# A graph layer on one core: opening, projection, attention masks and barriers rearranged, and four tile pairs' roots refined by GpSimd

## The chip, the core and the metric

The kernel runs on one core of a Trainium2 chip. The metric is the device time of one execution in microseconds (us); the time before is the median of three. The engines are TensorE (PE; its weight loads, PEld, overlap the products), VectorE (DVE), ScalarE (ACT), GpSimd (POOL) and SyncE (SP, which issues DMAs). Each runs its own instruction list in order and waits on semaphores for the others.

## The reference, cut to what matters

A layer over N = 1250 nodes of D = 512 features and 40000 edges: a graph attention network of two layers (8 heads each), beside a ReLU attention without softmax over all nodes, then a small mixture of experts.

```
xn  = layernorm(x)
h1  = relu(gat(xn, edges, W1, att_src1, att_dst1))          # first graph layer
gnn = log_softmax(gat(h1, edges, W2, att_src2, att_dst2))   # second graph layer
q, k, v = xn @ w_qkv, per head
mix = (layernorm(relu(q @ k.T * SCALE) @ v) * gamma + beta) @ w_out + b_out
x1  = x + gnn + mix
out = x1 + experts(layernorm(x1))

gat: h = x @ W; a_src = h . att_src; a_dst = h . att_dst      # per node and head
     weight of an edge = softmax over the edges into dst of leaky_relu(a_src[src] + a_dst[dst])
```

## The kernel before, in words

Nodes are cut into T = 10 tiles of R = 125, which work in U = 5 pairs. The stages are functions, each with one `nc.Block` in which every engine has a program of its own; the order of the work is the order in which each program is written out, with semaphores between them. A block ends with a barrier of all engines. `Semaphores.start_over` (lines 48 to 51) then clears the stage's semaphores and holds a second barrier; it is called five times, between the stages.

`constants` (637) is a small block at the head: GpSimd fills two 128x128 tiles and makes identities of them, `ident` in float32 and `identb` in bfloat16, with which PE transposes.

`project` (170) is the first stage. Its opening: ACT's queue loads tiles 0 and 1 of x, each in two pieces (`by_rows`, 73), and then the weights; SP's queue loads the edges' two lists in four pieces, later x tiles, and stores the logits' rows; GpSimd's loads small vectors and, later, the second layer's vectors and W2. DVE takes a pair's mean and variance (`stats`, 305), makes 1/sqrt of the variance by an integer guess and three Newton rounds of four instructions (`root_guess`, 153; `newton`, 161) and subtracts and scales (`normalise`, 315). PE transposes the two halves of a pair (`turn`, 511) into the one PSUM bank `p_xT`, and ACT copies each out (443). PE then runs 50 slots, SEGS = 10 for each pair: products for q and k, for the first layer's h, for v, and a row of logits (`row`), which ACT copies (`keep_row`). In between, from slot 7 on, PE counts edges as products of one-hot matrices: DVE builds these in 32 batches (`onehots`, lines 360 to 364), PE multiplies them (585), ACT and DVE unpack the counts into CT, a matrix of edge counts in uint16. DVE's order is written out (407 to 424): batches, and after every tenth batch plus 3 a pair's `stats`, plus 5 its `normalise`; after the batches the last `unpack`, `verify` (a tally of the counts), and `second_attention` (395), in which DVE multiplies eight blocks of W2 by two attention vectors and sums over each head (402, 403). PE ends the stage by transposing the rows of logits into columns (633), which ACT copies (506). `general_path` (651) is a guarded fallback that does not run with these edges; it reads a flag.

`attend` (733) is the ReLU attention, with the masks of the graph attention beside it. PE runs 100 units, in 50 doubles: scores of q and k (1046), and two units later their product with v (1060); ACT applies ReLU (913) and copies heads out (896). For each of the ten tiles a mask is made: DVE clips the counts of tile t to 0 or 1 (`clip`, 952), PE transposes them in two halves (`mask_T`, 1106, at doubles MASK_AT[t] and the next one, MASK_AT = 0, 6, 10, 13, 17, 20, 24, 27, 31, 34), and DVE turns each half into 0 or -BIG (`mask_part`, 954, instruction 958), at heads 5 and 7 of the tile before. The two halves share a PSUM bank, so PE's transposes of a half wait for the copy of the one before. SP stores masks for the second layer. DVE then looks for the largest score of each tile and head under the mask (`see`, line 971: two instructions a head, 80 in all). GpSimd folds the weights of the output product (853 to 878), and refines the roots of the attention's layernorm with `newton`, in this stage already. PE's last products for weights (1067, 1073) wait for `centre` on DVE (929). ACT takes the logarithm of the counts late (906), from a tile `tiny`, which GpSimd fills.

The stages behind, `gat_sums` (1133, called twice), `second_scores` (1358), `second_layer` (1470) and `residual_and_ffn` (1675), are touched only at their barriers.

The few lines that set the order around the change, of `project` and of `Semaphores`:

```
    def start_over(self):
        self.nc.clear_and_free_semaphores(self.held)
        self.nc.all_engine_barrier()
        self.held = []
...
            def normalise(u):
                root_guess(dve, link, rstd[:, :], var_eps[:, :], mv[:, :, 1])
                newton(dve, link, rstd[:, :], var_eps[:, :], scratch[:, :])
...
            unpack(cnt.SUPERS - 1)
            verify()
            second_attention()
```

Of the kernel before, what the change touches and what calls it, by code (L numbers as in the profile page):

```python
# [16 lines left out]
ALU = mybir.AluOpType  # L17
# [3 lines left out]
R = 125  # L21
# [11 lines left out]
class Semaphores:  # L33


    def __init__(self, nc):
        self.nc, self.held = nc, []
# [132 lines left out]
def project(nc, s, cnt, src, dst, x, w1, wqkv, att_src1, att_dst1, w2, att_src2, att_dst2, arena, arena2, WQKV, QK, V, CT, ident,  # L170
            adcol, w2att, h1_dram, rows_dram):
# [11 lines left out]
    FIRST_COUNT = 7  # L183
    BUFS = 3
    ROWS = 3
    RW = [min(128, ET - 128 * r) for r in range(ROWS)]
    with ExitStack() as ctx:
# [48 lines left out]
        p_xT, p_v = ps("p_xT", [128, BANK]), ps("p_v", [R, BANK])  # L236
# [15 lines left out]
        h1_stored = [sem(f"h1_stored{i}") for i in range(2)]  # L252
        block = ctx.enter_context(nc.Block())
# [3 lines left out]
        def _(sp):  # L257
            for j, a in enumerate((src, dst)):
# [20 lines left out]
        def _(pool):  # L279
            link = Chain(pool, pool_chain)  # L280
            with nc.allow_non_contiguous_dma(reason="small attention vectors, once"):
# [15 lines left out]
            for q in range(K2 // 2):  # L297
                if q >= 2:
                    pool.wait_ge(w2_used, q - 1)
                pool.dma_start(W2[q % 2], w2_rows[q]).then_inc(w2_loaded[q % 2], 16)  # L300

        @block.vector
        def _(dve):
            link = Chain(dve, vec_chain)

            def stats(u):
# [88 lines left out]
            def second_attention():  # L395

                dve.wait_ge(att2_loaded, 32)
                for k in range(K2):
                    if k % 2 == 0:
                        dve.wait_ge(w2_loaded[k // 2 % 2], 16 * (k // 4 + 1))  # L400
                    for j in range(2):
                        link(dve.tensor_tensor(prod, W2[k // 2 % 2][:, k % 2, :], att2[:, j, :], ALU.mult))
                        link(dve.tensor_reduce(w2att[:, k, j * H:(j + 1) * H], prod.rearrange("p (h c) -> p h c", h=H), AX, ALU.add))
                    if k % 2:
                        dve.sem_inc(w2_used, 1)
# [7 lines left out]
            for b in range(cnt.BATCHES):  # L413
                onehots(b)
# [1668 lines left out]
```

## Time and profile before

| what | value |
| --- | --- |
| three runs | 1110.18, 1110.58, 1112.17 us |
| median | 1110.58 us |
| the profiled execution | 1113.88 us, its span 1112.2 us |
| mean granted clock of PE | 0.954 |
| busy | PE 1013.6 us (91%), DVE 856.1 (77%), ACT 481.0 (43%), POOL 203.1 (18%) |

Stages, in the span's time: `project` from 0 to 258, `general_path` to 261, `attend` to 492, the first `gat_sums` to 692, `second_scores` to 718, `second_layer` to 835, the second `gat_sums` to 1030, the rest to the end. A row of a timeline has its start, its duration, engine, line, operation, output and inputs, and in brackets how long the engine had stood idle and what released it; "xN" is the number of instructions drawn together. A granted clock of 1 is 2.4 GHz, 0.5 is 1.2 GHz; a mean between them is a stretch with both. "L571" would be line 571 of the kernel.

### The profile page before, as it was taken

The page shows a single profiled execution, that of the slowest core. Times are in us where ns is not written, and L with a number is a line of the kernel's source. Part 1 is how long each engine was busy: PE and PEld are TensorE (multiplying, and loading weights), DVE is VectorE, ACT ScalarE, POOL GpSimd, SP SyncE. Part 2 cuts the span into 40 slices and gives each one's busy share as a digit, 9 for nine tenths or more (in the row PEclk, how much of TensorE's full clock was granted, in tenths as well). Part 3 has the DMA queues.
Part 4 walks back from the last instruction along what each step waited for, and adds up shares of the span by engine and source line. Part 5 has one row for each costly group of instructions (what it writes and reads, how often), then busy time and mean ns, then how long its engine had stood idle before and what let it go on. Part 6 is the DMA issues. An engine that isn't in the chain of part 4 may idle for free. (4 is left out here: it accounts for less than half of the span.)

```text
span 1112.2 us, 17948 instructions
## 1 busy us (share of the span) xinstructions
PE 1013.6 (91%) x6765; PEld 764.3 (69%) x6765; DVE 856.1 (77%) x1248; ACT 481.0 (43%) x761; POOL 203.1 (18%) x282
## 2 busy tenths in 40 slices
PE   4999899996998899958999998899977999999797
PEld 3766566654565666638999998544437999999463
DVE  3738667356579999559999991499999999994845
ACT  1212212313344355854757674311105666665542
POOL 1000000001234824331111210001001121120041
PEclk9999999997999899988999999899997999999889
DMA  7210101025244101339999992455537999994002
GB/s 237 76 38 23 54 19 38 20 75 198 86 128 139 47 26 42 115 81 220 218 226 222 212 220 42 128 174 157 133 100 186 217 200 194 214 249 99 1 1 92
DMA packets 44269, 137.63 MB, mean 124 GB/s; under 512 B 7182, under 2 KB 12734, under 8 KB 41402
## 3 DMA queue, kind: packets, MB, share of 16 engines
q0 software_dynamic: 15728, 62.57, 27.5%
q1 hardware_dynamic: 25530, 68.47, 19.7%
q10 hardware_dynamic: 2948, 5.76, 1.6%
q8 instruction: 38, 0.62, 0.2%
q14 instruction: 25, 0.20, 0.1%
HBM read 65.77 MB, written 19.81 MB: 77 GB/s over the span
## 5 line engine op out<-in xcount | busy, mean ns | idle before, releaser
L1330 PE MATMUL p_sums<-h,work 125*125 x1400 | 160.1, 277 | 3.9 <-ACT work L1287 3.9
L1330 PEld LDWEIGHTS p_sums<-h,work 125*125 125x125 f32 x1400 | 158.8, 191 | 4.4 <-issue 4.4
L1330 PE MATMUL p_sums<-h,counts_then_work 125*125 x1400 | 157.3, 274 | 1.1 <-ACT counts_then_work L1287 1.1
L1330 PEld LDWEIGHTS p_sums<-h,counts_then_work 125*125 125x125 f32 x1400 | 155.9, 188 | 1.3 <-issue 1.3
L913 ACT ACTIVATE relu_scores<-p_scores 125x500 f32<-125x500 f32 x200 | 103.2, 593 | 112.9 <-PE p_scores L1046 112.9
L1287 ACT ACTIVATE counts_then_work<-counts_then_work,a_src_times_slope 125x1250 f32<-125x1250 f32 x80 | 106.7, 1336 | 69.3 <-DMA counts_then_work<-weights_then_logs 36.9
L1287 ACT ACTIVATE work<-work,a_src_times_slope 125x1250 f32<-125x1250 f32 x80 | 104.7, 1334 | 51.3 <-DVE work L1236 38.3
L1231 DVE SCALAR_TENSOR_TENSOR work<-weights_then_shift_rows,a_src_times_rest 128x1250 f32<-128x1250 f32 x80 | 118.6, 1516 | 5.6 <-POOLq L46 5.4
L1231 DVE SCALAR_TENSOR_TENSOR counts_then_work<-weights_then_shift_rows,a_src_times_rest 128x1250 f32<-128x1250 f32 x80 | 118.6, 1513 | 0.3
L1046 PE MATMUL p_scores<-qk 64*125 64x250 f32 x800 | 100.9, 392 | 10.4 <-PEq L50 9.9
L1046 PEld LDWEIGHTS p_scores<-qk 64*125 64x125 f32 x800 | 73.9, 188 | 34.7 <-issue 24.7
L1060 PE MATMUL p_heads<-relu_scores,v 125*64 125x250 f32 x800 | 97.2, 386 | 0.0
L1600 DVE CUSTOM_DVE_ANT_0 see_junk<-counts_then_work,masks_then_mix_rows 125x1250 bf16<-125x1250 f32 x56 | 77.9, 1461 | 0.3 <-DVE shift_columns L1467 0.3
L1060 PEld LDWEIGHTS p_heads<-relu_scores,v 125*64 125x64 f32 x800 | 53.6, 138 | 32.1 <-ACT relu_scores L913 9.2
L529 PE MATMUL p_qk<-weights_then_logs,weights_x 128*128 128x250 f32 x320 | 73.6, 384 | 1.6 <-ACT weights_then_logs L443 1.4
L1278 POOL DMA_DIRECT2D counts_then_work<-weights_then_logs x48 | 41.8, 870 | 177.8 <-DVE counts_then_work L1231 177.8
L539 PE MATMUL p_h<-weights_then_logs 128*125 128x512 f32 x160 | 72.7, 599 | 0.0
L971 DVE CUSTOM_DVE_ANT_0 see_junk<-weights_then_logs 125x1250 bf16<-125x1250 f32 x40 | 64.4, 1611 | 7.6 <-DVE weights_then_logs L958 5.5
L1236 DVE TENSOR_TENSOR work<-work,weights_then_logs 125x1250 f32<-125x1250 f32 x48 | 69.9, 1455 | 0.0
L529 PEld LDWEIGHTS p_qk<-weights_then_logs,weights_x 128*128 128x128 f32 x320 | 60.6, 194 | 9.6 <-ACT weights_then_logs L443 2.5
L971 DVE CUSTOM_DVE_ANT_0 weights_then_logs<-weights_then_logs 125x1250 bf16<-125x1250 f32 x40 | 60.9, 1523 | 3.4 <-DVE counts_then_work L947 2.0
L1278 POOL DMA_DIRECT2D work<-weights_then_logs x32 | 28.0, 874 | 149.3 <-DVE work L1231 149.3
(278 smaller groups left out, 1370.7 us busy)
## 6 DMA issues: line engine op xcount, KB each, us to landing
counts_then_work<-weights_then_logs POOLq DMA_DIRECT2D x48, 625.0 KB, 8.7
weights_then_shift_rows<-shift_rows SPq DMA_DIRECT2D x16, 1250.0 KB, 7.3
work<-weights_then_logs POOLq DMA_DIRECT2D x32, 625.0 KB, 8.7
weights_then_logs<-a_src_rows SPq DMA_DIRECT2D x8, 625.0 KB, 9.1
h_rows<-weights_then_logs SPq DMA_DIRECT2D x10, 451.5 KB
counts_then_work<-a_src_rows SPq DMA_DIRECT2D x7, 625.0 KB, 5.4
h<-h_rows SPq DMA_DIRECT2D x3, 1128.8 KB
weights_x<-in_L_mix_w_qkv ACTq DMA_DIRECT2D x3, 1024.0 KB, 12.2
```

Of the source, the lines that this page charges most:

```text
L529: last = pe.matmul(p_qk[r % 2][:, m % 2 * P2:(m % 2 + 1) * P2], WQKV[:, k, m * 128:(m + 1) * 128], xT[u % 2][:, k, :], start=k == 0, stop= ...
L539: last = pe.matmul(p_h1[n][:, :], xT[u % 2][:, k, i * R:(i + 1) * R], W1[:, k, n * BANK:(n + 1) * BANK], start=k == 0, stop=k == KC - 1)
L913: act.activation(at[n % RING][:, e, :, :].rearrange("p j r -> p (j r)"), p_s[n % 2 * 2 + e][:, 0:2 * P2], ACT.Relu, scale=SCALE).then_inc( ...
L971: dve.tensor_tensor_reduce(out=junk[n % 2], in0=a_src[:, h, :], in1=mk[t % 2], scale=1.0, scalar=-3.0e38, op0=ALU.add, op1=ALU.max, accum_ ...
L1046: last = pe.matmul(p_s[n % 2 * 2 + e][:, j * P2:(j + 1) * P2], QK[e * C:(e + 1) * C, M // 2 + p, (2 * jj + j) * R:(2 * jj + j + 1) * R], Q ...
L1060: last = pe.matmul(p_o[q % 2][e * C:(e + 1) * C, 0:P2], V[:, 2 * jj + j, (2 * p + e) * C:(2 * p + e + 1) * C], at[n % RING][:, e, j, :], s ...
L1231: dve.scalar_tensor_tensor(p[j], rows[i][:, 0, :], as8[:, j, ds(h, 1)], rows[i][:, 1, :], ALU.add, ALU.max)\
L1236: dve.tensor_tensor(p[j][0:R, :], p[j][0:R, :], logs[0:R, j, :], ALU.add).then_inc(logits, 1)
L1278: pool.dma_start(p[j], logs[:, j, :], accum_op=ALU.add).then_inc(added[j], 16)
L1287: act.activation(p[j][0:R, :], p[j][0:R, :], ACT.Exp, bias=as2[:, j, ds(h, 1)]).then_inc(weights, 1)
L1330: last = pe.matmul(p_o[i][d // PB][0:R, d % PB * OW:(d % PB + 1) * OW], p[j][0:R, d * R:(d + 1) * R], values, start=j == 0 and d % PB == 0 ...
L1600: dve.tensor_tensor_reduce(out=junk[n % 2][:, :], in0=row, in1=masks[t], scale=1.0, scalar=-3.0e38, op0=ALU.add, op1=ALU.max, accum_out=pe ...
```

## The change

- `constants` goes; its six instructions stand at the head of GpSimd's program in `project`, and PE waits for them before its first transpose.
- Tile 1 of x is loaded by SP, ahead of the edges; ACT loads tile 0 alone.
- The transposes of tile 1 go into the bank `p_v`, without a wait for ACT, right after those of tile 0 and ahead of the edges'.
- For the second to fifth pair the root's guess follows the statistics, and GpSimd does the Newton rounds: `roots((1,))` before its loads for the second layer, (2, 3) after the second load of W2, (4,) after the third. DVE waits for `root_done` in `normalise`.
- `second_attention` does one block of W2 a call: two calls after batch 13, three after batch 23, three after the last `unpack`, before `verify`.
- The last pair's row product and its copy move from the tenth to the eighth slot of the pair, and the transposes of the rows into columns follow PE's last v.
- The mask copies (`mask_part`) move from DVE to ACT: one activation (Identity, scale BIG, bias -BIG), after the ReLU of an odd unit. `see` waits for the mask of its tile. GpSimd fills `tiny` and `minus_big` ahead of its loads.
- `start_over` no longer clears, and holds no barrier; GpSimd clears the old semaphores at the head of the next stage (`clear_old`).

```diff
-        self.nc.clear_and_free_semaphores(self.held)
-        self.nc.all_engine_barrier()
-        self.held = []
+        assert not self.old
+        self.old, self.held = self.held, []
+
+    def clear_old(self):
+        if self.old:
+            self.nc.clear_and_free_semaphores(self.old)
+        self.old = []
...
+    SECOND_AT = (13, 13, 23, 23, 23, cnt.BATCHES, cnt.BATCHES, cnt.BATCHES)
...
+            by_rows(sp, x_loaded, xs[1][:, :], x[R:2 * R, :])
...
+            pool.memset(ident[:, :], 0.0).then_inc(zeros_ready, 1)
+            pool.memset(identb[:, :], 0.0).then_inc(zeros_ready, 1)
+            pool.wait_ge(zeros_ready, 2)
+            for m in (ident, identb):
+                pool.affine_select(out=m[:, :], in_=m[:, :], compare_op=ALU.not_equal, fill=1.0, base=0,
+                                   pattern=[[-1, 128]], channel_multiplier=1).then_inc(ident_ready, 1)
...
+            def roots(of):
+                for u in of:
+                    pool.wait_ge(root_guessed, u)
+                    newton(pool, link, rstd[:, :], var_eps[:, :], scratch[:, :])
+                    pool.sem_inc(root_done, 1)
+
+            pool.wait_ge(ident_ready, 2)
             pool.wait_ge(att_loaded, 16 * 2)
+            roots((1,))
             pool.wait_ge(oh_ready, 1)
...
                 pool.dma_start(W2[q % 2], w2_rows[q]).then_inc(w2_loaded[q % 2], 16)
+                if q == 1:
+                    roots((2, 3))
+                if q == 2:
+                    roots((4,))
...
+                if u:
+                    root_guess(dve, link, rstd[:, :], var_eps[:, :], mv[:, :, 1])
+                    dve.sem_inc(root_guessed, 1)
 
             def normalise(u):
-                root_guess(dve, link, rstd[:, :], var_eps[:, :], mv[:, :, 1])
-                newton(dve, link, rstd[:, :], var_eps[:, :], scratch[:, :])
+                if u:
+                    dve.wait_ge(root_done, u)
+                else:
+                    root_guess(dve, link, rstd[:, :], var_eps[:, :], mv[:, :, 1])
+                    newton(dve, link, rstd[:, :], var_eps[:, :], scratch[:, :])
...
+            def second_attention(k):
+                if k == 0:
+                    dve.wait_ge(att2_loaded, 32)
+                if k % 2 == 0:
+                    dve.wait_ge(w2_loaded[k // 2 % 2], 16 * (k // 4 + 1))
+                for j in range(2):
+                    link(dve.tensor_tensor(prod, W2[k // 2 % 2][:, k % 2, :], att2[:, j, :], ALU.mult))
+                    link(dve.tensor_reduce(w2att[:, k, j * H:(j + 1) * H], prod.rearrange("p (h c) -> p h c", h=H), AX, ALU.add))
+                if k % 2:
+                    dve.sem_inc(w2_used, 1)
...
+                for k in range(K2):
+                    if SECOND_AT[k] == b:
+                        second_attention(k)
...
+            for k in range(K2):
+                if SECOND_AT[k] >= cnt.BATCHES:
+                    second_attention(k)
             verify()
...
-            for i in range(2):
-                by_rows(act, x_loaded, xs[i][:, :], x[i * R:(i + 1) * R, :])
+            by_rows(act, x_loaded, xs[0][:, :], x[0:R, :])
...
+                    if u < U - 1:
+                        keep_row(u)
...
-                if t:
+                if t > 1:
                     pe.wait_ge(xT_out, t)
+                to = p_v if t == 1 else p_xT
                 for k in range(KC):
-                    last = pe.transpose(p_xT[:, k * R:(k + 1) * R], xn[t % 2][:, k * 128:(k + 1) * 128], ident[0:R, 0:R])
+                    last = pe.transpose(to[:, k * R:(k + 1) * R], xn[t % 2][:, k * 128:(k + 1) * 128], ident[0:R, 0:R])
...
+            def columns():
+                pe.wait_ge(row_out, U)
+                for t in range(T):
+                    last = pe.transpose(p_xT[0:R, t * 2 * H:(t + 1) * 2 * H], rows[:, t * R:(t + 1) * R], ident[0:2 * H, 0:2 * H])
+                last.then_inc(col_done, 1)
+
+            pe.wait_ge(ident_ready, 2)
             turn(0)
+            turn(1)
...
+                    if u < U - 1:
+                        row(u)
...
+            link(pool.memset(tiny[:, :], 1.0e-30))
+            link(pool.memset(minus_big[:, :], -BIG))
+            pool.sem_inc(tiny_ready, 1)
...
+            def mask_part(t, half):
+                act.wait_ge(mask_T_done, 2 * t + half + 1)
+                if t == 0 and half == 0:
+                    act.wait_ge(tiny_ready, 1)
+                if half == 0 and t >= 2:
+                    act.wait_ge(mask_stored[t % 2], 32 * (t // 2))
+                    act.wait_ge(see_done, (t - 1) * H)
+                act.activation(mk[t % 2][:, half * HALF * R:(half + 1) * HALF * R].rearrange("p (t r) -> p t r", r=R),
+                               p_mb[:, 0:HALF * RS].rearrange("p (t r) -> p t r", r=RS)[:, :, 0:R], ACT.Identity, scale=BIG,
+                               bias=minus_big[:, 0:1]).then_inc(mask_ready if half else mask_half, 1)
...
+                if n % 2:
+                    for t in range(T):
+                        for half in range(2):
+                            if 2 * (MASK_AT[t] + half) + 1 == n:
+                                mask_part(t, half)
...
+                if h == 0:
+                    dve.wait_ge(mask_ready, t + 1)
```

## Rows read from the trace of the kernel before

**Rows 1.** Windows: us, then busy PE, PEld, DVE, ACT, POOL; clock, DMA, GB/s.

```profile
19.66:251.15 231.49, 225.38 (x1097) 147.06 (x1097) 143.65 (x274) 51.67 (x82) 3.96 (x6) 0.99 0.16 47
251.15:261.04 9.89, 0.00 (x0) 0.00 (x0) 6.40 (x10) 0.30 (x1) 0.00 (x0) 0.53 0.00 0
261.04:492.19 231.15, 215.50 (x1760) 143.14 (x1760) 171.87 (x266) 120.67 (x232) 95.40 (x141) 0.97 0.29 96
133.00:143.70 10.70, 6.93 (x20) 3.50 (x20) 10.56 (x16) 2.98 (x3) 0.00 (x0) 0.68 0.17 48
356.00:372.00 16.00, 9.93 (x62) 6.20 (x62) 15.18 (x21) 3.68 (x8) 11.40 (x16) 0.79 0.30 83
```

**Rows 2.** Timeline, opening.

```profile
0.80 0.20 POOL L642 MEMSET ident<- 128x128 f32 x1 [0.29 <-POOLq L2074]
...
2.39 0.46 ACTq L75 DMA_DIRECT2D x_in<-in_x  x1
...
3.97 0.42 ACTq L76 DMA_DIRECT2D x_in<-in_x  x1
...
9.17 1.29 DVE L309 BATCH_NORM_STATS2 ln_stat<-x_in 125x6 f32<-125x512 f32 x2 [9.17 <-DMA x_in<-in_x]
...
19.66 0.79 PE L529 MATMUL p_qk<-weights_then_logs,weights_x 128*128 128x250 f32 x1 [0.68 <-ACT weights_then_logs L443]
```

**Rows 3.** Timeline, DVE in the fourth tile pair.

```profile
120.44 1.29 DVE L309 BATCH_NORM_STATS2 ln_stat<-x_in 125x6 f32<-125x512 f32 x2 [11.98 <-DMA x_in<-in_x]
...
127.07 0.16 DVE L156 TENSOR_SCALAR ln_var_eps<-ln_mean_var 125x2 f32<-125x2 f32 x1
...
130.05 1.00 DVE L321 TENSOR_SCALAR xn<-x_in,ln_mean_var,ln_rstd 125x512 f32<-125x512 f32 x2
```

**Rows 4.** Waits of PE, 0 to 262 us: total, times, longest (us).

```profile
PE p_counts L585 <- DVE onehot_d L364: 4.7, 3, 3.8
...
PE p_xT L633 <- ACT weights_then_shift_rows L464: 0.5, 1, 0.5
```

**Rows 5.** Timeline, the projection's end.

```profile
251.19 0.30 ACT L506 ACTIVATE att_columns<-p_xT 125x160 f32<-125x160 f32 x1 [1.35 <-PE p_xT L633]
...
257.29 0.69 DVE L403 TENSOR_REDUCE w_att<-weights_then_shift_rows 128x8 f32<-128x512 f32 x1
```

**Rows 6.** Groups, 261 to 492 us: busy us, mean ns | idle before, releasers.

```profile
L913 ACT ACTIVATE relu_scores<-p_scores 125x500 f32<-125x500 f32 x200 | 103.2, 593 | 112.9 <-PE p_scores L1046 112.9
...
L1106 PE MATMUL p_mask<-ident_bf,weights_then_logs 125*125 125x125 bf16 x100 | 10.4, 239 | 10.5 <-DVEq L961 7.2 <-DVE weights_then_logs L952 3.3
L958 DVE TENSOR_SCALAR weights_then_logs<-p_mask 125x625 bf16<-125x625 bf16 x20 | 9.6, 482 | 19.9 <-PE p_mask L1106 19.6 <-DVE mix_rstd L158 0.2
...
L1073 PE MATMUL p_mix_out<-weights_x,mix_heads_T 128*125 128x512 f32 x8 | 3.7, 605 | 1.1 <-DVE weights_x L929 1.1
...
L906 ACT ACT_TABLE_LOAD x1 | 1.3, 1283 | 0.0
```

**Rows 7.** Timeline, GpSimd's root steps in the attention.

```profile
378.40 0.19 POOL L165 TENSOR_TENSOR mix_scratch<-mix_scratch,mix_var_eps 125x1 f32<-125x1 f32 x1
378.68 0.19 POOL L166 TENSOR_SCALAR mix_scratch<-mix_scratch 125x1 f32<-125x1 f32 x1
...
423.69 1.29 POOL L166 TENSOR_SCALAR mix_scratch<-mix_scratch 125x1 f32<-125x1 f32 x1
```

**Rows 8.** Timeline, two more idle times of DVE in the projection.

```profile
171.66 0.69 DVE L309 BATCH_NORM_STATS2 ln_stat<-x_in 125x6 f32<-125x512 f32 x1 [10.33 <-DMA x_in<-in_x]
...
222.95 0.16 DVE L386 TENSOR_REDUCE tally<-found 125x1 f32<-125x5 f32 x1 [13.16 <-ACT counts_then_work L474]
```

**Rows 9.** Lines 49 and 50: duration ns min/median/max, first and last start us.

```profile
L49 POOLq EVENT_SEMAPHORE_RANGE_CLEAR  x5: 69/196/399, 258.5 to 835.4; - x5
...
L50 SPq EVENT_SEMAPHORE  x5: 17/17/17, 259.0 to 835.8; - x5
```

**Rows 10.** Timeline, attention, PE's wait for a clip.

```profile
359.44 0.33 PE L1106 MATMUL p_mask<-ident_bf,weights_then_logs 125*125 125x125 bf16 x2 [3.27 <-DVE weights_then_logs L952]
```

More of the change, by code:

```diff
@@ L234, in project @@
         tally, onec, wrong = sb("tally", [R, 2]), sb("ones_column", [R, 1]), sb("wrong", [1, 4])
-        p_xT, p_v = ps("p_xT", [128, BANK]), ps("p_v", [R, BANK])
+        p_xT, p_v = ps("p_xT", [128, BANK]), ps("p_v", [128, BANK])
         p_h1 = [ps(f"p_h1{i}", [R, BANK]) for i in range(2)]
@@ L252, in project @@
         h1_stored = [sem(f"h1_stored{i}") for i in range(2)]
+        zeros_ready, ident_ready, root_guessed, root_done = (sem(n) for n in ("zeros_ready", "ident_ready", "root_guessed", "root_done"))
+        s.sems.clear_old()
         block = ctx.enter_context(nc.Block())
@@ L393, in verify @@
                 link(dve.tensor_copy(cnt.wrong_i[:, :], wrong[:, 2:3]))
[L395 to L405, printed above, removed]
+            def second_attention(k):
[8 more added lines that the diff above has]
+                    dve.sem_inc(w2_used, 1)
             stats(0)
@@ L442, in keep_xT @@
                     act.wait_ge(row_done, u - 1)
-                act.activation(xT[u % 2][:, :, i * R:(i + 1) * R], p_xT[:, 0:KC * R].rearrange("p (k r) -> p k r", k=KC),
+                act.activation(xT[u % 2][:, :, i * R:(i + 1) * R], (p_v if t == 1 else p_xT)[:, 0:KC * R].rearrange("p (k r) -> p k r", k=KC),
                                ACT.Copy).then_inc(xT_out, 1)
@@ L459, in keep_v @@
                 act.wait_ge(v_done, t + 1)
-                act.activation(V[:, t, :], p_v[:, :], ACT.Copy).then_inc(v_out, 1)
+                act.activation(V[:, t, :], p_v[0:R, :], ACT.Copy).then_inc(v_out, 1)
             def keep_row(u):
@@ L492, in _ @@
                     keep_v(2 * u + 1)
+                    if u < U - 1:
+                        keep_row(u)
+                if u == U - 1 and g == 7:
                     keep_row(u)
@@ L548, in v @@
                 for k in range(KC):
-                    last = pe.matmul(p_v[:, :], xT[u % 2][:, k, i * R:(i + 1) * R], WQKV[:, k, 2 * D:3 * D],
+                    last = pe.matmul(p_v[0:R, :], xT[u % 2][:, k, i * R:(i + 1) * R], WQKV[:, k, 2 * D:3 * D],
                                      start=k == 0, stop=k == KC - 1)
@@ L595, in _ @@
                 last.then_inc(edges_T, 1)
-            turn(1)
             for slot in range(SEGS * U):
@@ L610, in _ @@
                     v(2 * u + 1)
+                    if u < U - 1:
+                        row(u)
+                    else:
+                        columns()
+                if u == U - 1 and g == 7:
                     row(u)
@@ L630, in _ @@
                     pe.matmul(p_cnt[1][0:1, 0:2], onec[:, :], tally[:, :], start=True, stop=True).then_inc(tally_done, 1)
-            pe.wait_ge(row_out, U)
-            for t in range(T):
-                last = pe.transpose(p_xT[0:R, t * 2 * H:(t + 1) * 2 * H], rows[:, t * R:(t + 1) * R], ident[0:2 * H, 0:2 * H])
-            last.then_inc(col_done, 1)
-def constants(nc, s, ident, identb):
-    zeros_ready, ident_ready = s.sems.new("zeros_ready"), s.sems.new("ident_ready")
-    with nc.Block() as block:
-        @block.gpsimd
-        def _(pool):
-            pool.memset(ident[:, :], 0.0).then_inc(zeros_ready, 1)
-            pool.memset(identb[:, :], 0.0).then_inc(zeros_ready, 1)
-            pool.wait_ge(zeros_ready, 2)
-            for m in (ident, identb):
-                pool.affine_select(out=m[:, :], in_=m[:, :], compare_op=ALU.not_equal, fill=1.0, base=0,
-                                   pattern=[[-1, 128]], channel_multiplier=1).then_inc(ident_ready, 1)
-            pool.wait_ge(ident_ready, 2)
 def general_path(nc, s, cnt, CT):
@@ L670, in general_path @@
         s.sems.begin_at(1, used, out)
+        s.sems.clear_old()
         block = ctx.enter_context(nc.Block())
@@ L791, in attend @@
         nm, cols = sb("neg_max_1", [R, T, H]), sb("shift_columns_1", [R, T, H, 2])
-        rows, tiny = shift_rows[1][0:2 * H, 0, :], sb("tiny", [R, 1])
+        rows, tiny, minus_big = shift_rows[1][0:2 * H, 0, :], sb("tiny", [R, 1]), sb("minus_big", [R, 1])
         p_s = [ps(f"p_scores{i}", [R, BANK]) for i in range(4)]
@@ L1010, in _ @@
             clip(0)
-            for half in range(2):
-                mask_part(0, half)
             for t in range(T):
```

26 lines of the change are left out of this document (8 added, 18 removed).

## The prediction

> **What bounds the kernel now.** I read three views in this order. The windows by stage: from 19.66 to 251.15 us PE is busy 225.4 of 231.5 us, from 261.04 to 492.19 us 215.5 of 231.2, so in projection and attention PE sets the pace, and a microsecond is worth something where PE stands idle or starts later than it could. Between them lie 9.89 us with no matmul at all and 6.4 us of DVE work [rows 1]. The timelines say what PE stands for: in the opening for a chain x load, DVE layernorm, transposes [rows 2], in the fourth tile pair [rows 3] and twice more for DVE's one-hots, 4.7 us in all [rows 4], at the projection's end for DVE's last products [rows 5]. The groups by line do the same for the attention: PE waits 10.5 us for DVE at the mask transposes and 1.1 at the bias rows [rows 6]. From 492 us on nothing is edited but the barriers.
>
> **The change, part by part.** The profiled execution took 1113.88 us (span 1112.2), 3.3 above the median of 1110.58. The parts are read from its stretches, and their sum is taken off the median, unscaled.
>
> A, opening. The block that makes the identities goes, so the first DMAs leave at about 0.80 us in place of 2.39 [rows 2]: 1.6 sooner. GpSimd's two fills and two selects still run then, hidden, since PE needs the identities only after the layernorm; its two small loads, which followed them, are not delayed. The second x tile (two issues, about 0.5 each [rows 2]) moves from ACT's queue to the head of SP's. So the last issue of x starts at about 1.30 in place of 3.97, 2.7 sooner, ACT's weight loads start sooner too, and the four edge loads, now behind two more issues of SP, about where they were. Lower end for x: 1.6, if the load itself takes as long as now. Upper end: 4.7, the 2.7 and the 2.0 of the four edge issues that no longer go ahead of the second tile. I take 3.3, nearer to the issue, which is what the rows show; the first qk product waited 0.68 for ACT's copy of the second transpose [rows 2]; with that transpose ahead of the edges', into the free bank of p_v, the edges' transposes cover the copy: 0.7. A = 4.0 (2.3 to 5.4).
>
> B, projection. Guess and refinement of a root are 15 small DVE instructions from 127.07 to 130.05, 0.20 each: 0.6 for the guess, 2.4 for the 12 steps [rows 3]. The guess moves ahead of two one-hot batches, so PE's next counts wait about 0.6 in each of three tile pairs: 1.8 more. The 12 steps go to GpSimd, where DVE then waits for them with the next one-hots queued behind. No row has GpSimd beside one-hots. Lower bound: a step is 0.28 from the next when DVE leaves it alone (0.19 busy [rows 7]), all 12 done in 3.4, under the 5.1 or so of two one-hot batches between the statistics and 127.07 [rows 3]. Upper bound: beside DVE's looks the same step takes 1.29 [rows 7], over 12 of them. I take one step per DVE instruction, the kind of work nearest to one-hots: six steps beside the six instructions, six free ones (1.7), so DVE waits 1.7 and gains 0.7. PE's longest wait for one-hots, 3.8 [rows 4], lies in the fourth pair and becomes 3.8 - 0.7 - 0.6 = 2.5; the other two, 0.9 together, go. Stalls: 4.7 before, 2.5 + 1.8 = 4.3 after. B = 0.4 (-1 to +2). The clock at 133 to 143.7 was 0.68 on average, 3.4 us lost [rows 1]; I leave that loss in, and keep it as an upside.
> What the rows show there the Trainium skill (SBUF — State Buffer, Who interferes with whom) says of all such pairs: a DVE instruction with two SBUF inputs shuts out a GpSimd instruction that reads SBUF until it ends. The one-hots have two SBUF inputs; by that rule B is 0.4, without it about 2. No run here shows the pair.
> GpSimd's waits for guesses have queued behind them: the att2 and first W2 loads behind the first (over long before the one-hots that start those loads), the third W2 load behind the second and third, the last behind the fourth. DVE needs these at batch 23 and after the last batch, tens of us later: nothing.
>
> C, tail. DVE's products for the second layer are eight blocks of four instructions, 0.69 busy and 0.72 apart, of which the last starts at 257.29; ACT ends at 251.49 [rows 5]. Two of the eight blocks (5.8) go into the 11.98 us for which DVE awaits x [rows 3], three (8.7) into a like wait of 10.33, three into 13.16 before the tally [rows 8]. If that cover goes, batch 14 or 24 is late by the excess. The last row product moves two slots forward, so the column transposes no longer wait 0.5 for ACT's copy [rows 4]. SP's last store (rows, then the final tile) has landed by then. Stage end 257.98 to 251.0: C = 7.0.
>
> D, barriers. A second barrier costs the clear (69 to 399 ns) and about 0.45 around it: the first clear starts at 258.5, and SP goes on at 259.0 [rows 9]. Five: 2.2, and 1.1 of clears. In the general path GpSimd clears first and then reads its flag, so 0.5 comes back. D = 2.8 (2.0 to 3.3).
>
> E, attention. DVE loses 20 mask copies of 0.48; ACT gains 20 of 625 columns, between 0.59 (its own 500-column read of PSUM) and 0.74 (scaled); I take 0.74: 14.8 us under 112.9 us in which ACT waited for PE [rows 6]. Behind a waiting mask copy stand ACT's ReLUs, and PE for them, but PE's transposes come before those ReLUs end. The looks now wait for ACT's mask, not for a copy in DVE's own order, so DVE's 19.9 us of waits for transposes mostly go [rows 6]. PE's five waits for mask copies (7.2) and the wait for the centred weights (1.1) go. The wait for a clip (3.27 at 359.44 [rows 10]) shrinks: DVE comes sooner by the ten copies that it has shed by then (4.8) and by its own waits for transposes, PE by 1.1 and half of the 7.2 (4.7); of the 3.3 I leave 1.9. In 356 to 372 the clock averaged 0.79, 3.4 us of full clock lost around those waits [rows 1]; with shorter ones I take 3.0 back. The two fills ahead of GpSimd's weight loads cost 0.5 of slack only. E = 7.2 + 1.1 + 1.4 + 3.0 = 12.7 (8 to 15).
>
> Sum: 4.0 + 0.4 + 7.0 + 2.8 + 12.7 = 26.9. 1110.58 - 26.9 = 1083.7; 1084.
>
> **Rivals.**
> 1. DVE stays the bound in the attention: without its copies (9.6) it still has 162 of its 172 us, looks above all, and PE only meets it at the next clip. Then E is half, 6.5, and the time 1090. For: DVE was busy nearly all of 356 to 372 [rows 1]. Against: five of six waits were on the copies themselves. Chance 0.2.
> 2. Shorter waits leave the clock at full: the 3.4 of 133 to 143.7 comes too, and free GpSimd steps give 1.6: 1079. For: 9.89 us without matmuls ran at 0.53, denser stretches at 0.97 and more [rows 1]. Against: 2.5 us of waiting stays. Chance 0.17.
> 3. Slower: ACT must reload its tables between ReLU and the mask's Identity, two loads of 1.28 at each of 20 copies [rows 6]. A copy then takes 0.74 + 2.57 = 3.31. ACT waits 112.9 us over 100 units of two ReLUs, 1.13 a unit; if only the next unit's wait takes it up, PE is 2.18 late, 20 times, 44 in all: 1128. It decides once a copy costs ACT over 2.5 (1.13 and 26.9/20). Against: ReLU and copy share one table now, and the stage's one load is before the logarithms [rows 6]; PE also has a second unit's values in hand. Chance 0.04. The Trainium skill (ScalarE: Activation LUTs, Table sets: the hidden batching unit) has the cheap functions, identity among them, in every set: by it this does not happen; no run here has Identity in this stage.
> 4. The change does not do what it says: the opening is bound by the load itself, not by issue. Then A is 2.3: 1085.5. It moves no sign.
>
> **How the numbers follow.** Forecast 0.59 (rival 4 within it), rivals 0.20, 0.17, 0.04. The range takes in rival 1 with A at its lower end and B at its own (1090 + 1.7 + 1.4) and rival 2 with the like on the other side (1079 - 1.4 - 1.6): 1076 to 1093; what lies beyond is rival 3 and two bounds missed together, under 0.2. About 0.2% (2.2 us) is what a measurement of this kernel can tell from no change. Faster by more: 0.95; within: 0.015; slower: 0.035.
>
> **What would show it.** First x issue near 0.8, layernorm near 6, first qk near 15.6. In the fourth pair GpSimd steps of up to 1.4 us beside one-hots, and a stall of PE near 2.5. Products in DVE's gaps, and DVE idle at the projection's end, attention starting near 247. In the attention 20 ACT copies of 0.74 and no table load before the logarithms, waits of PE at mask transposes near 2 in place of 10.5, the stage some 218 long. One barrier per stage end. Wrong if PE's waits in the attention stay above 6, or if the layernorm starts after 8.

## The result and the profile after

The changed kernel takes 1084.85 us (median of four runs, 1083.5 to 1087.61), beside 1110.38 for the kernel before in the same comparison: a ratio of 0.9772, 95% interval 0.9749 to 0.9796, or 25.3 us less (22.7 to 27.9). Forecast were 1084 us and a sum of 26.9. The profiled execution took 1084.86 us, its span 1083.2.

The windows by stage of the changed kernel (columns as in [rows 1]): projection from the first qk product on, the gap behind it, the attention, and the two stretches that answer to the low clocks of [rows 1].

```profile
15.75:246.38 230.63, 225.04 (x1098) 147.09 (x1097) 142.20 (x235) 51.86 (x83) 24.88 (x54) 0.99 0.17 52
246.38:248.80 2.42, 0.00 (x0) 0.03 (x1) 0.00 (x0) 0.00 (x1) 0.00 (x0) 1.00 0.00 0
248.80:463.93 215.13, 212.92 (x1760) 141.66 (x1760) 161.28 (x246) 134.25 (x251) 113.00 (x140) 0.98 0.32 101
128.00:139.00 11.00, 8.62 (x34) 3.97 (x33) 10.70 (x17) 3.20 (x4) 0.00 (x0) 0.84 0.28 92
344.00:360.00 16.00, 16.00 (x142) 10.85 (x140) 15.23 (x22) 9.98 (x20) 10.70 (x18) 1.00 0.33 92
```

The second window starts at the end of ACT's last copy; from PE's last product at 246.04 to the first score product PE pauses 2.76 us, where the kernel before paused 9.94 (251.15 to 261.09), and no DVE work is left in the pause. The attention lasts 215.13 us. Measured the same way, from the first score product at 261.09 to the end of ACT's last copy at 489.08, it lasted 227.99 before:

```profile
261.09:489.08 227.99, 215.50 (x1760) 143.11 (x1760) 171.87 (x266) 120.67 (x231) 95.02 (x139) 0.98 0.29 95
```

So 10.3 of the 12.9 us gained are idle time of PE (12.5 before, 2.2 now), and 2.6 are shorter products (the number of products is the same). The stretch around the clip's wait runs at a clock of 1.00 and without a pause, in place of 0.79.

Timeline of the changed kernel, opening; these rows answer to [rows 2].

```profile
0.81 0.44 ACTq L79 DMA_DIRECT2D x_in<-in_x  x1
...
1.27 0.43 SPq L80 DMA_DIRECT2D x_in<-in_x  x1
...
5.53 1.29 DVE L335 BATCH_NORM_STATS2 ln_stat<-x_in 125x6 f32<-125x512 f32 x2 [5.53 <-DMA x_in<-in_x]
...
13.52 2.30 PE L641 MATMUL p_counts<-ident,weights_then_logs 128*125 128x128 f32 x6 [0.80 <-DVEq L361]
15.75 5.67 PE L568 MATMUL p_qk<-weights_then_logs,weights_x 128*128 128x250 f32 x13
```

x is there 3.64 us sooner and the first qk product starts 3.91 sooner. It no longer waits for ACT's copy, but PE now waits 0.80 for the edges ahead of it. The next two fences are PE's waits (answering to [rows 4]) and the fourth tile pair's timeline (to [rows 3]).

```profile
PE p_counts L624 <- DVE onehot_d L396: 4.3, 4, 2.4
PE p_scores L1086 <- PEq L689: 2.8, 1, 2.8
PE p_mask L1146 <- DVE weights_then_logs L1003: 1.0, 1, 1.0
```

```profile
119.75 1.46 DVE L394 TENSOR_TENSOR onehot_s<-iota_s,source_key 125x1250 bf16<-125x1250 int16 x1
119.86 1.41 POOL L170 TENSOR_SCALAR ln_scratch<-ln_scratch 125x2 f32<-125x2 f32 x1
...
121.35 0.57 POOL L171 TENSOR_TENSOR ln_rstd<-ln_rstd,ln_scratch 125x2 f32<-125x2 f32 x1
...
125.33 0.19 POOL L170 TENSOR_SCALAR ln_scratch<-ln_scratch 125x2 f32<-125x2 f32 x1
...
125.89 1.00 DVE L353 TENSOR_SCALAR xn<-x_in,ln_mean_var,ln_rstd 125x512 f32<-125x512 f32 x2 [1.51 <-POOLq L310]
```

A GpSimd step that starts beside a one-hot ends with it: 1.41 beside 1.46 us, 0.57 in what is left of the short one, 0.19 when DVE stands. Of the twelve steps six are drawn out beside one-hots, to between 0.28 and 1.42 us, and six take 0.19 (the first, which starts just ahead of a one-hot, and the last five). DVE waits 1.51 us for them.

Groups of the attention (columns as in [rows 6]).

```profile
L959 ACT ACTIVATE relu_scores<-p_scores 125x500 f32<-125x500 f32 x200 | 103.3, 593 | 80.5 <-PE p_scores L1086 80.5
...
L1015 DVE CUSTOM_DVE_ANT_0 weights_then_logs<-weights_then_logs 125x1250 bf16<-125x1250 f32 x40 | 61.1, 1528 | 27.4 <-ACT weights_then_logs L941 24.8 <-DVE counts_then_work L998 1.3 <-DVE mix_rstd L162 0.9
...
L941 ACT ACTIVATE weights_then_logs<-p_mask,minus_big 125x625 bf16<-125x625 bf16 x20 | 16.1, 804 | 0.8 <-PE p_mask L1146 0.8
...
L1146 PE MATMUL p_mask<-ident_bf,weights_then_logs 125*125 125x125 bf16 x100 | 10.3, 236 | 1.3 <-DVE weights_then_logs L1003 1.3
...
L952 ACT ACT_TABLE_LOAD x1 | 1.3, 1283 | 0.0
```

ACT's copies take 0.80 us each, and no wait of PE is put down to them; PE's waits at the mask transposes are 1.3 in place of 10.5. DVE still waits, 24.8 us at the looks for ACT's masks, but nothing stands behind it that PE needs.

### The profile page after: what moved, and what is told of

Its sections match the earlier page's. It is cut to its first block and busy times, and to the rows that moved or that the text cites. A ratio compares the mean times of both kernels' runs of the same rounds, so it can differ in the third digit from the quotient of the medians.

```text
span 1083.2 us, 17878 instructions
## 1 busy us (share of the span) xinstructions
PE 1007.0 (93%) x6765; PEld 759.4 (70%) x6765; DVE 837.6 (77%) x1180; ACT 494.3 (46%) x781; POOL 242.0 (22%) x331
## 5 line engine op out<-in xcount | busy, mean ns | idle before, releaser
L959 ACT ACTIVATE relu_scores<-p_scores 125x500 f32<-125x500 f32 x200 | 103.3, 593 | 80.5 <-PE p_scores L1086 80.5
L1015 DVE CUSTOM_DVE_ANT_0 weights_then_logs<-weights_then_logs 125x1250 bf16<-125x1250 f32 x40 | 61.1, 1528 | 27.4 <-ACT weights_then_logs L941 24.8
L1015 DVE CUSTOM_DVE_ANT_0 see_junk<-weights_then_logs 125x1250 bf16<-125x1250 f32 x40 | 61.3, 1533 | 0.6 <-DVE mix_rstd L162 0.6
## 6 DMA issues: line engine op xcount, KB each, us to landing
weights_then_logs<-a_src_rows SPq DMA_DIRECT2D x8, 625.0 KB, 14.7
```

Source lines behind the costliest of these rows:

```text
L959: act.activation(at[n % RING][:, e, :, :].rearrange("p j r -> p (j r)"), p_s[n % 2 * 2 + e][:, 0:2 * P2], ACT.Relu, scale=SCALE).then_inc( ...
L1015: dve.tensor_tensor_reduce(out=junk[n % 2], in0=a_src[:, h, :], in1=mk[t % 2], scale=1.0, scalar=-3.0e38, op0=ALU.add, op1=ALU.max, accum_ ...
```

## The experiments

All times in the last two columns are read from each profile's timeline: the first score product of the attention, and the end of ACT's last copy in it less that start.

| kernel | ratio to before (95%) | attention starts | attention lasts |
| --- | --- | --- | --- |
| before | 1 | 261.09 | 227.99 |
| changed | 0.9772 (0.9749 to 0.9796) | 248.80 | 215.13 |
| before, opening alone | 0.9974 (0.9957 to 0.9992) | 258.45 | 228.12 |
| before, tail alone | 0.9962 (0.9939 to 0.9984) | 256.34 | 228.65 |
| before, barriers alone | 0.9984 (0.9969 to 1.0) | 261.21 | 228.10 |
| before, masks alone | 0.9883 (0.9858 to 0.9908) | 260.55 | 213.25 |
| before, roots alone | 0.9989 (0.9975 to 1.0002) | 261.29 | 227.37 |
| changed, roots on DVE | 0.9787 (0.9764 to 0.9809) | 253.30 | 214.02 |
| changed, products in the gap | 0.9734 (0.9714 to 0.9754) | 247.74 | 213.55 |
| changed, x earlier | 0.9683 (0.966 to 0.9706) | 240.75 | 214.33 |
| changed, masks copied twice | 0.9767 (0.9742 to 0.9793) | 248.85 | 215.28 |
| x earlier, roots on DVE | 0.9685 (0.9665 to 0.9705) | 240.43 | 214.30 |
| x earlier, gap filled | 0.9672 (0.9649 to 0.9694) | 240.86 | 214.34 |
| changed, again | 0.9759 (0.9738 to 0.978) | 248.44 | 214.28 |

**The changed kernel again**, to read the others by.

> The changed kernel itself, unaltered, on the same chip as the others of this set: 0.977 of the kernel before, attention 215.1 us long, first qk product between 15.4 and 16.5 by the arrival of the edges. What its stages differ by from the profile shown is the scatter that the comparisons have to be read with.

The ratio agrees within the intervals; the attention is 0.85 us shorter and the first qk product at 15.49. So one profile's stage is good to about a microsecond, and less than that is not read from it.

**The opening alone**: the kernel before with this part of the change and no other.

```diff
+            by_rows(sp, x_loaded, xs[1][:, :], x[R:2 * R, :])
...
-                by_rows(act, x_loaded, xs[i][:, :], x[i * R:(i + 1) * R, :])
+            by_rows(act, x_loaded, xs[0][:, :], x[0:R, :])
...
-        constants(nc, s, ident, identb)
```

> The kernel before with the opening's edits alone (identities made inside the projection, tile 1 of x on SP, its transposes into p_v ahead of the edges'). Theory 1, the parts lie one behind the other on PE's path and add: first qk product at about 15.8 us in place of 19.66, and the whole of it reaches the end, 3.9 us, about 1106.5. Theory 2, a shared reserve: the 3.9 are partly eaten by the projection's later waits (DVE for x, the one-hots), 1 to 2 us at the end, about 1109.

First qk at 16.18 (PE waited 1.6 for the edges here), the attention 2.64 sooner, 2.9 us in the ratio (0.9 to 4.8). Between the theories: 3.5 us at the first product, of which 0.8 are lost until the attention. But waits did not eat them: from the first qk product to the last product PE stands idle 6.1 us in this profile as in the one before. Its 1097 products took longer in sum, 226.25 us in place of 225.38: PE was slow for longer at the start, 12 products in the first 4.63 us in place of 8 in 3.37, before it went on at 0.2 us each.

**The tail alone**: `second_attention` spread and the last row product earlier, on the kernel before.

```diff
-            verify()
-            second_attention()
+            for k in range(K2):
+                if SECOND_AT[k] >= cnt.BATCHES:
+                    second_attention(k)
+            verify()
```

> The kernel before with the projection's tail alone (second_attention spread over batches 13 and 23 and the end, the last row product two slots earlier). Theory 1: all 7.0 us come off, about 1103.4; DVE's products no longer follow PE's last product. Theory 2, the cover is not whole: the blocks at 13 and 23 hold up the next one-hots and PE waits at the counts, 3 to 5 us in place of 7, about 1106, with PE's waits for one-hots above 6 in place of 4.7.

PE's waits for one-hots (total, times, longest) with the tail alone, the roots alone, and the changed kernel with its roots on DVE:

```profile
PE p_counts L593 <- DVE onehot_d L365: 6.3, 3, 3.8
```

```profile
PE p_counts L601 <- DVE onehot_d L380: 4.8, 4, 2.4
```

```profile
PE p_counts L607 <- DVE onehot_d L379: 6.4, 4, 3.8
```

Theory 2 in size: waits for one-hots 6.3 us, PE's last product 1.7 later than before, the attention 4.75 sooner in place of 7. But not by its mechanism: DVE had cover left. Timeline of this kernel in the fifth pair:

```profile
167.55 0.71 POOL L301 DMA_DIRECT2D weights_then_shift_rows<-in_L_gnn_W  x1 [52.14 <-DVEq L405]
...
167.94 0.33 SPq L75 DMA_DIRECT2D x_in<-in_x  x1
...
173.68 1.29 DVE L310 BATCH_NORM_STATS2 ln_stat<-x_in 125x6 f32<-125x512 f32 x2 [3.46 <-DMA x_in<-in_x]
...
177.93 0.76 PE L593 MATMUL p_counts<-onehot_d,onehot_s 125*125 125x56 bf16 x10 [1.82 <-DVE onehot_d L365]
```

DVE was done with its three blocks and still stood 3.46 us for x. x took 5.74 us from its first issue at 167.94 to the statistics; in the kernel before it took 3.94 (issue at 167.72 in its timeline, statistics at 171.66 [rows 8]). What is new beside it is the last load of W2, which GpSimd issues at 167.55, as soon as DVE's fourth block frees the buffer. In the changed kernel the same rows are:

```profile
162.49 0.33 SPq L79 DMA_DIRECT2D x_in<-in_x  x1
...
166.32 1.29 DVE L335 BATCH_NORM_STATS2 ln_stat<-x_in 125x6 f32<-125x512 f32 x2 [1.54 <-DMA x_in<-in_x]
...
171.38 0.76 PE L624 MATMUL p_counts<-onehot_d,onehot_s 125*125 125x56 bf16 x10 [0.71 <-DVE onehot_d L396]
...
175.85 0.74 POOL L322 DMA_DIRECT2D weights_then_shift_rows<-in_L_gnn_W  x1 [0.59 <-POOL ln_rstd L171]
```

There the load of W2 stands in GpSimd's program behind the fourth pair of roots, 13 us after x was issued, and x takes 3.83 us. So the roots keep the load from being issued just ahead of x.

**The roots alone**, and **the changed kernel with its roots on DVE**.

```diff
+                if u:
+                    dve.wait_ge(root_done, u)
+                else:
+                    root_guess(...)
+                    newton(dve, ...)
```

> The kernel before with the roots of the second to fifth pair on GpSimd alone. Undone in the changed kernel, they cost 4.5 us at the attention's start. Theory 1, they are worth that by themselves: the wait of 3.8 shrinks to about 2.4, and the low clock behind it with it, PE's last product of the projection 2 to 4 us before 251.15, the whole 2 to 4 us less, about 1108. Theory 2, their worth comes with the spread of second_attention, which makes DVE the later one: alone the forecast's 0.4, product near 250.8, the whole about 1110.5.

> The changed kernel with the roots of all five pairs back on DVE (guess and twelve steps in one piece, as before), all else as changed. The spread of second_attention alone raised PE's waits for one-hots from 4.7 to 6.3 us. Theory 1, GpSimd's steps are what lets the spread pay: waits for one-hots at 6 to 7 us in place of 4.3, PE's last product of the projection 2 to 3 us later than 246.0, the whole about 1087.5. Theory 2, the roots are worth the 0.4 of the forecast wherever they stand: waits near 4.7, the product at about 246.5, the whole about 1085.3.

Alone they move PE's last product from 251.15 to 250.85, with a first qk that was 0.3 earlier: nothing, and 1.2 us (-0.2 to 2.8) in the ratio. Theory 2, though the 3.8 shrinks to 2.38: three waits of 0.8 come in its place, 4.8 in all as against 4.7. The low clock behind the 3.8 shrinks too, as theory 1 had it (a mean of 0.94 from 112 to 142 us in place of 0.89). That it does not show in PE's last product has a second reason at the projection's start: in this profile PE gets 15 products done in the first 6.21 us behind the first qk product, 0.41 us each, and only then goes on at 0.20 each. In the kernel before, the slow stretch was 3.37 us. No root that was moved had run by then.

Taken out of the changed kernel, they cost 4.5 us at the attention's start: 0.7 from a first qk at 16.50, 2.1 of waits (6.4 in place of 4.3), most of the rest a longer low clock (a mean of 0.89 from 112 to 142 us in place of 0.94). So theory 1. The waits have two sources, which the profiles tell apart. In the fourth pair PE waits 3.75 to 3.85 us in all six profiles with the roots on DVE and the late x, with or without a load of W2 near, and 2.38 or 2.39 in all five with GpSimd's: 1.4 us, and they are DVE's time. In the fifth pair PE waits 0.8 with the roots alone and 0.7 in the changed kernel, but 1.82 with the tail alone and 1.65 here, where W2's load is again issued just ahead of x:

```profile
165.43 0.71 POOL L315 DMA_DIRECT2D weights_then_shift_rows<-in_L_gnn_W  x1 [52.61 <-DVEq L419]
165.81 0.33 SPq L79 DMA_DIRECT2D x_in<-in_x  x1
...
171.38 1.29 DVE L324 BATCH_NORM_STATS2 ln_stat<-x_in 125x6 f32<-125x512 f32 x2 [3.29 <-DMA x_in<-in_x]
```

x takes 5.57 us, as with the tail alone. That is 0.9 us, put down to the order of the loads (the two waits before these are 0.2 shorter together).

**The x loads earlier**: the changed kernel with SP's loads for the next pair but one between the two stores of h of a pair, and the edges' transposes behind the first qk product.

```diff
                 for i in range(2):
                     t = 2 * u + i
                     sp.wait_ge(h1_out, 2 * t + 2)
                     by_rows(sp, h1_stored[i], ...)
+                    if i == 0 and u + 2 < U:
+                        x_pair(u + 2)
```

> The changed kernel with SP's load of the next pair but one ahead of the second store of h of a pair (it stood behind that store and the row's), and the edges' transposes behind the first qk product. Theory 1, PE's waits for one-hots come from DVE standing at the statistics for a late x, with the one-hots queued behind: waits near 1 in place of 4.3, no low clock near 130, first qk at about 13, the whole 5 to 7 us less, about 1079. Theory 2, they come from DVE's own work between two batches (normalising, unpacking): the 2.4 at 132 stays, and only the opening gains, 1 to 2 us, about 1083.5.

```profile
112.00:142.00 30.00, 30.00 (x172) 21.66 (x172) 24.72 (x34) 6.41 (x9) 5.97 (x12) 1.00 0.17 53
```

0.9683, theory 1 and more: no wait for one-hots is left, the clock is 1.00 from 112 to 142 us with PE busy 30.00 of 30, first qk at 13.11, PE's last product at 237.99 in place of 246.04. DVE waits 4.7 us for x in the projection in place of 24.5. It beats both kernels. The two edits were not run apart.

**The same with all roots on DVE.**

> The variant with SP's earlier x loads and the edges' transposes behind the first qk product, but with all roots back on DVE. Theory 1, GpSimd's roots only shorten a chain that starts at a late x: with x early there is no wait left for them to shorten, PE's waits for one-hots 0 to 0.5, the last product near 238.0, the time that of the variant with GpSimd's roots within 1 us (0.968 of the kernel before). Theory 2, DVE's 2.4 us a pair matter by themselves: waits of 1 to 2 us again, the last product 2 to 4 us later, 0.971.

0.9685, last product at 237.67: theory 1. With x early, it makes no difference where the roots are refined.

**The masks alone** (the edits of `attend` on the kernel before), and **every mask copied twice** (two lines more in the changed kernel):

```diff
+                act.activation(mk[...], p_mb[...], ACT.Identity, scale=BIG, bias=minus_big[:, 0:1]).then_inc(mask_first, 1)
+                act.wait_ge(mask_first, 2 * t + half + 1)
                 act.activation(mk[...], p_mb[...], ACT.Identity, scale=BIG, bias=minus_big[:, 0:1]).then_inc(...)
```

> The kernel before with the mask copies on ACT alone. Theory 1: all of the attention's 12.9 us come from this move, 10.3 of them waits of PE and 2.6 its clock: about 1097.5, and PE's waits at the mask transposes near 1.3 in place of 10.5. Theory 2: the earlier start of the stage (no 9.9 us without matmuls ahead of it) gave part of it, by the clock: 10 us or less, about 1100.5.

> The changed kernel with every mask copy of ACT done twice, the second after the first (20 more of 0.79 us). It prices the rival of a dearer copy. Theory 1, ACT has the time: PE's products stand between, and the attention grows by less than 0.5 us in all, the whole 1084.9 to 1085.5. Theory 2, as the rival had it: ACT's wait of a unit, about 0.8 now, is all that can hide it, a copy of 1.6 reaches PE by 0.8 or more at each of 20, 16 us, about 1101.

Alone the move takes 14.7 us off the attention, and 13.0 (10.2 to 15.8) in the ratio: theory 1, with PE's waits at the mask transposes at 0.5. The 1.0 to 1.9 us by which the changed kernel's two profiles are longer are waits for a clip (1.3 and 1.7 in place of 0.5) and, in the first, a longer low clock (below). Doubled, the copies add 15.7 us of ACT work, its waits at the ReLUs fall from 80.5 to 64.9, and the attention is 215.28 us long, beside 215.13 and 214.28 in the changed kernel's two profiles: theory 1, ACT has that time, to within the scatter of a microsecond.

**The barriers alone.**

```diff
-        self.nc.clear_and_free_semaphores(self.held)
-        self.nc.all_engine_barrier()
+        self.old, self.held = self.held, []
```

> The kernel before with the five second barriers gone alone (old semaphores cleared by GpSimd at the head of the next stage). Theory 1, as forecast: 2.8 us, about 1107.6. Theory 2, other work hides part of each barrier (the two around the general path gave 0.64 together in the trace after, 0.44 from clear to clear): 1.5 to 2.0 us, about 1108.7.

1.8 us in the ratio (0 to 3.4). From DVE's last product to the first instruction of the attention it is 2.35 us in place of 3.11, so 0.76 for two barriers:

```profile
261.21 0.29 DVE L954 TENSOR_TENSOR counts_then_work<-counts_then_work,ident 125x125 uint16<-125x125 uint16 x1 [2.35 <-PEq L661]
```

From the attention's end to the end of the span the five profiles that have the barriers take 621.2 us on average (620.1 to 623.1), the nine without them 620.1 (617.4 to 624.3): 1.1 for three, less than the scatter. Theory 2 is the nearer.

**Products in the gap**, four in the general path, and then eight in all on top of the earlier x, with one clear less.

```diff
         def _(pe):
+            for i in range(4):
+                pe.matmul(p[i % 2][:, 0:128], ident[:, 0:R], ident[:, :], start=True, stop=True)
```

> The changed kernel with four products of the identity with itself at the head of PE's program in the general path, whose results nobody reads. Theory 1, the low clock at the attention's start (0.5 from about 249.9 to 256.5) follows from PE's idle 2.8 us before it: with the products in the gap the stretch stays at 1.0, some 3 us come off the attention, the whole about 1081.7. Theory 2, the clock falls there for another reason (the end of the projection, the mask transposes): still 0.5 after 250, no change, 1084.9 or some tenths more.

> The variant with the earlier x loads and, in the gap between projection and attention, two unread products at the projection's end and six in the general path, and the old semaphores cleared at the attention's head alone. Theory 1: with PE's pauses in that gap down from 0.82 and 0.83 us (four products) to some 0.4, the granted clock stays at 1.0 at the attention's start, 1.9 us more than four products gave, and the clear gives 0.3: attention some 212 us long, 0.964 of the kernel before. Theory 2: the clock falls there however short the pauses are: attention near 213.5, 0.966.

Windows around the gap, one fence each: the masks alone, the changed kernel, the changed kernel with four products, and x earlier with eight.

```profile
250.61:260.55 9.94, 0.01 (x1) 0.04 (x1) 6.40 (x11) 0.30 (x1) 0.00 (x0) 0.66 0.00 0
260.55:264.00 3.45, 3.45 (x16) 2.67 (x16) 2.84 (x4) 1.07 (x2) 2.42 (x6) 0.50 0.73 192
264.00:268.00 4.00, 3.80 (x36) 2.79 (x36) 0.51 (x2) 3.79 (x8) 0.93 (x3) 1.00 0.85 281
```

```profile
246.04:248.80 2.76, 0.00 (x0) 0.03 (x1) 0.00 (x0) 0.30 (x1) 0.00 (x0) 1.00 0.00 0
248.80:249.90 1.10, 1.10 (x10) 1.10 (x12) 0.52 (x2) 0.00 (x0) 0.24 (x3) 0.99 0.15 36
249.90:256.50 6.60, 5.61 (x30) 3.99 (x27) 2.69 (x4) 3.98 (x7) 3.12 (x6) 0.50 0.89 280
```

```profile
244.97:247.74 2.77, 1.11 (x10) 0.98 (x9) 0.00 (x0) 0.30 (x1) 0.00 (x0) 1.00 0.00 0
247.74:251.70 3.96, 3.88 (x20) 3.08 (x21) 3.21 (x5) 1.46 (x3) 3.11 (x7) 0.57 0.73 197
```

```profile
238.71:240.86 2.15, 1.55 (x12) 1.41 (x13) 0.00 (x0) 0.00 (x0) 0.00 (x0) 1.00 0.00 0
240.86:246.00 5.14, 3.08 (x27) 2.58 (x29) 3.54 (x5) 2.61 (x5) 3.37 (x8) 1.00 0.66 225
```

The third column from the end is the granted clock; 0.50 is 1.2 GHz. Behind a pause of 9.94 us PE works 3.45 us at the low level; behind the pause of 2.76 in the changed kernel the clock is still full at first, falls 1.1 us into the work and stays low for 6.60. Four products leave 3.96 us at a mean of 0.57, and the clock falls all the same: theory 2 as to the clock. Beside the changed kernel's second profile, where 3.40 us behind the pause ran at 0.50, nothing of it is saved. The ratio of 0.9734 is 2.8 and 4.2 us below the changed kernel's two, with an interval that reaches into theirs, and what it comes from is open. With eight, and two pauses of 0.3 us left, it stays at 1.00 (one profile), and PE's products take 210.24 us in place of 211.85 with the earlier x alone. So theory 1 holds as to the clock and not as to the time: the attention is no shorter, since PE now stands at the first mask transpose 2.06 us for its clip:

```profile
241.73 2.14 DVE L1060 MEMSET weights_then_logs<- 32x2500 f32 x1 [0.58 <-DVE counts_then_work L1006]
...
244.88 0.50 PE L1154 MATMUL p_mask<-ident_bf,weights_then_logs 125*125 125x125 bf16 x5 [2.06 <-DVE weights_then_logs L1011]
```

A fill of 2.14 us stands in DVE's program ahead of that clip. Moving the clip ahead of it was not tried. 0.9672 is the lowest ratio of all, but its interval and that of the earlier x alone lie over each other; which is faster is not settled.

## Why the prediction held, term by term

**The total** was right, forecast 26.9, measured 25.3 (22.7 to 27.9), and so were the stages: to the attention's start 12.3 us, the attention 12.9 (12.7). For the start the terms give 4.0 + 0.4 + 7.0 and 0.8 of D (two barriers with clears of 0.29 and 0.07, less the 0.5 that comes back), 12.2, so a start at 248.8, as measured. The "near 247" among the signs took all five barriers off ahead of the attention, though three lie behind it.

**A, opening**: 3.9 at the first qk product against 4.0. x came 3.64 sooner against 3.3. Of that 2.69 are the last issue of x (1.28 in place of 3.97); the rest is a load that was shorter from there to the statistics, 4.25 in place of 5.20. So rival 4, the load unchanged, falls. One step failed in passing: the edges' transposes do cover ACT's copy, but they wait for the edges themselves (0.5 to 1.8 us by profile), which the working left out. Alone, 2.6 of it reach the attention.

**B, projection**: the mechanism came out as worked out: six steps beside one-hots and six free, as forecast, DVE's wait 1.51 (1.7), the longest stall 2.4 (2.5), all stalls 4.3 (4.3). The rule of the Trainium skill (SBUF — State Buffer, Who interferes with whom), that a DVE instruction with two SBUF inputs shuts out a GpSimd instruction that reads SBUF until it ends, agrees with the rows: 1.41 us beside 1.46. Alone the roots are worth the 0.4, within what can be measured.

**C, tail**: in the changed kernel it came out. The projection's end, which had come 6.83 us behind PE's last product, comes 0.34 behind it, and the wait of 0.46 before the column transposes is gone: 6.95 against 7.0. What the working missed is that this rests on B. It said that GpSimd's W2 loads wait behind the roots at a cost of "nothing", and looked only at when DVE needs them. It did not see that this waiting does good: without the roots the spread frees W2's buffer just as SP asks for x, x comes later though the cover holds, and the tail alone gives 4.75 of its 7.0. Likewise the roots, worth 0.4 by the working, are worth 3.8 beside the spread (4.5 less the later first qk). That the load stands behind the fourth roots, and so clear of x, is nowhere in the working: the term was right by luck. That the two loads slow each other is inferred from the times of issue and landing in four kernels; no run moved the load of W2 alone, and in the fourth pair, where that load goes out 1.5 us ahead of x, nothing of it shows: x takes 4.39 us with the tail alone and 4.54 with the roots on DVE, and 4.49 in the kernel before, without it.

**D, barriers**: 1.8 (0 to 3.4) against 2.8; the bound below was 2.0. Two of them gave 0.76, as their terms say (0.8); the shortfall lies with the three behind the attention, 1.1 against 2.0, and is within the scatter there. The cost that a clear adds at a stage's head was priced for the general path alone; whether that is the reason is not shown.

**E, attention**: 10.3 of waits against 9.7, and 2.6 of shorter products, put down to the clock, against 3.0. Rival 1 falls, since PE waits 1.3 at the mask transposes. Rival 3 falls twice: the stage has its one table load, where the Trainium skill (ScalarE: Activation LUTs, Table sets: the hidden batching unit) has identity in every set, and a doubled copy (1.6 us) cost PE no more than the scatter, where the rival's sum (what exceeds 1.13, 20 times) asks for 9 us, so its price was wrong too. Why (PE has more than one unit's products in hand, by the order of its program) is argued, not measured. That DVE's waits would mostly go was wrong: 19.6 us for PE became 24.8 for ACT; PE does not stand for them. A copy took 0.80 in place of 0.74.

**Rival 2** came half: the stretch in the fourth pair ran at 0.84 in place of 0.68, behind a stall of 2.4 in place of 3.8. It is not in the sum: from the first qk product to the last PE's products took 225.04 us in place of 225.38. As with the roots alone, PE was slow for longer at the start, 14 products in the first 5.43 us in place of 8 in 3.37. What the rival wanted is what the earlier x gives.

## What to carry to other kernels

Price a moved step's transfers by what they meet, not only by who waits for them: list, for each load that the step frees or starts, what its neighbour queues issue in the same microseconds. (That the neighbour costs time is inferred here, from 5.57 and 5.74 us beside 3.83 and 3.94.) Where several engines wait for one another around a late load, ask for the load sooner first. Moving x's loads ahead of one store, with the edges' transposes moved as well, brought PE's last product 8.05 us forward here, of which 4.3 are the waits for one-hots that went, and it made the work that had been moved off DVE worth nothing. Parts that were forecast one by one are to be tried one by one: terms can be right together and still hang on one another.

## What the runs showed that was not expected

Shortening PE's pause between two stages did not shorten the work at the low clock behind it. Behind the pauses of 9.2 to 10.4 us, in the five profiles that have them, PE worked 3.2 to 5.2 us at 0.50. Behind 2.8 us, in six profiles, it was 3.25 to 6.60, whether the clock fell in the pause, as with x earlier, or up to 1.1 us into the work, as in the changed kernel; behind 3.5 us, with the tail alone, 5.96. The changed kernel's own two profiles differ by a factor of two: 6.60 us above, and in the second run 3.30:

```profile
249.00:252.30 3.30, 2.82 (x16) 2.04 (x13) 2.92 (x4) 1.75 (x4) 2.83 (x5) 0.50 0.82 235
```

Only eight unread products in the pause kept it up, in the one profile there is, and with the clock up the wait was for the next engine.
